# 64-row score matmuls in opposite array halves, and keys moved from SBUF to SBUF

**Profile.** One profiled execution on the slowest core, in us unless ns is written; L12 is line 12 of the kernel. 1 busy time (PEld: TensorE's weight loads), 2 busy tenths in 40 slices (PEclk: granted clock), 3 DMA queues, 4 the chain that ended last, 5 costly groups with the idle time before them and its releaser, 6 DMA issues.

```text
span 500.4 us, 9468 instructions
## 1 busy us (share of the span) xinstructions
PE 360.4 (72%) x3001; PEld 236.1 (47%) x3001; DVE 378.9 (76%) x1216; ACT 261.1 (52%) x526; POOL 159.3 (32%) x351
## 2 busy tenths in 40 slices
PE   0238999999999548999813889999999815950037
PEld 0112566666665335989701246666665403410037
DVE  7699999999973554574346999999999352789892
ACT  1110477767778126334301067777787712699841
POOL 0832234546553277300073334453432010000000
PEclk9999999999999658999965579999999975985559
DMA  8156343233311012145124113221210000000002
GB/s 220 44 143 236 108 111 96 74 97 108 94 45 60 5 57 61 49 174 191 48 63 107 42 44 79 65 63 52 58 45 2 3 1 0 1 0 0 0 2 84
DMA packets 54175, 34.14 MB, mean 68 GB/s; under 512 B 4950, under 2 KB 51030, under 8 KB 54126
## 3 DMA queue, kind: packets, MB, share of 16 engines
q1 hardware_dynamic: 48862, 29.47, 20.1%
q10 hardware_dynamic: 4240, 1.97, 1.6%
q0 software_dynamic: 1024, 2.10, 1.4%
HBM read 16.26 MB, written 10.49 MB: 53 GB/s over the span
## 4 chain that ended last, share of the span: by engine, by line
PE 47%; DVE 20%; issue 13%; ACT 6%; DMA 5%; POOL 5%; SPq 2%; ACTq 1%; POOLq 0%; DVEq 0%
PE ps L755 10%; PE ps L722 8%; PE ps L742 7%; DVE mx L642 6%; PE ps L995 3%; DMA qstack<-mt 3%; PE ps L1207 3%; PE ps L986 3%; PE ps L1201 3%; DVE am L1116 2%; PE ps L792 2%; DVE kstack L1132 1%; PE ps L780 1%; PE ps L818 1%; PE ps L771 1%
## 5 line engine op out<-in xcount | busy, mean ns | idle before, releaser
L642 DVE TENSOR_REDUCE mx<-ps 128x2 f32<-128x512 f32 x256 | 172.8, 686 | 9.4 <-PE ps L742 9.0
L513 ACT ACTIVATE ex<-ps 128x512 f32<-128x512 f32 x256 | 137.8, 603 | 24.5 <-PE ps L722 23.1
L742 PE MATMUL ps<-kstack,qstack 122*128 122x256 bf16 x512 | 95.3, 302 | 13.1 <-DVE mx L642 8.5
L722 PE MATMUL ps<-qstack,kstack 128*128 128x256 bf16 x512 | 80.9, 279 | 4.7 <-ACT ex L513 3.2
L755 PE MATMUL ps<-ex,vpad 128*32 128x256 f32 x1024 | 68.5, 385 | 0.1
L742 PEld LDWEIGHTS ps<-kstack,qstack 122*128 122x128 bf16 x512 | 45.8, 102 | 45.3 <-DVE mx L642 32.8
L722 PEld LDWEIGHTS ps<-qstack,kstack 128*128 128x128 bf16 x512 | 46.5, 100 | 23.7 <-ACT ex L513 11.6
L1207 PE MATMUL ps<-w3t,kstack 128*128 128x128 f32 x96 | 13.2, 309 | 39.0 <-ACT kstack L1088 39.0
L755 PEld LDWEIGHTS ps<-ex,vpad 128*32 128x32 f32 x1024 | 26.7, 109 | 24.8 <-issue 11.1
L490 POOL TENSOR_SCALAR xn<-x,nw,nmr 128x128 f32<-128x128 f32 x32 | 14.1, 447 | 57.4 <-DVE nmr L604 57.1
L1207 PEld LDWEIGHTS ps<-w3t,kstack 128*128 128x128 f32 x96 | 13.0, 224 | 39.9 <-ACT kstack L1088 39.9
(11 more groups left out here) (189 smaller groups left out, 628.0 us busy)
## 6 DMA issues: line engine op xcount, KB each, us to landing
kstack<-kd SPq DMA_DIRECT2D x32, 192.0 KB, 3.0
qstack<-qparts SPq DMA_DIRECT2D x96, 64.0 KB, 2.6
w<-in_L_ffn_W SPq DMA_DIRECT2D x16, 256.0 KB, 3.1
kd<-c SPq DMA_DIRECT2D x6, 512.0 KB, 2.7
kd<-c SPq DMA_DIRECT2D x6, 384.0 KB, 3.6
ot<-xs_d SPq DMA_DIRECT2D x23, 64.0 KB, 1.8
ys_d<-on SPq DMA_DIRECT2D x23, 64.0 KB, 1.6
ctxt<-in_ctx SPq DMA_DIRECT2D x4, 256.0 KB, 6.3
```

What stands on the lines that cost most here:

```text
L513: C.activation(ex[:, n % 4, r, :, :], st_bank[u % 3][:, :].rearrange("p (k q) -> p k q", k=2), ACT.Exp, scale=ISQ).then_inc(sm("exp_done"), 1)
L642: V.reduce_max(mx[:, n % 2, :, r, p], a_bank[u % 3][:, :].rearrange("q (t k) -> q t k", t=2), AX.X).then_inc(sm("red_done"), 1)
L722: last = T.matmul(st_bank[u % 3][:, S * t:S * t + S], kstack[:, b % RING, r, s, P * t:P * t + P], qstack[:, b % RING, s, :], start=(t == 0 ...
L742: last = T.matmul(a_bank[u % 3][:, S * t:S * t + S], qstack[0:MROW, n % RING, p, P * t:P * t + P], kstack[0:MROW, n % RING, r, p, :], star ...
```

**Timings so far.**

- time, median of 3: 502.71 us
- the three runs: 504.11, 501.74, 502.71 us
- span of the profiled execution (first to last instruction; its device time is not listed apart from the three runs): 500.4 us
- TensorE busy: 360.4 us (72%)
- VectorE busy: 378.9 us (76%)
- ScalarE busy: 261.1 us (52%)
- GpSimd busy: 159.3 us (32%)

**Reference program.**

```python
x = x + _L0_xattn_ref(_layernorm(x), ctx, ctx, L0_w_out, L0_b_out)   # keys and values are the context itself
x = x + _L0_ffn_ref(_layernorm(x), Wr, W1, W2)                       # 8 experts, the first choice of each token
x = x + _L1_xattn_ref(_layernorm(x), ctx, ctx, W_Q, b_Q, W_K, b_K, W_V, b_V, W_O, b_O)
x = x + _L1_ffn_ref(_layernorm(x), w_gate, w_up, w_down)             # quantized gated feed-forward
# attention of both layers: 16 heads of 8 dimensions
scores = einsum('bhqd,bhkd->bhqk', qh, kh) / sqrt(8)
out = einsum('bhqk,bhkd->bhqd', softmax(scores, axis=-1), vh)
```

**Change tried.** The key stack loses its head axis: each head of a pair has its own 64 rows (48 of parts, two of the maximum), and a score matmul uses 64-row tiles (62 rows for the maximum), one head per array half. In each step the maximum matmuls of one head and the exponential matmuls of the other, in the opposite half, are issued alternately. The maximum is split into two parts instead of three and moved by two DMAs. Keys go by six copies a batch straight from the split keys in SBUF to the key stack; those of the second layer's first four batches are issued in the expert loop. The key stack is half as large, so the feed-forward's blocks lie elsewhere.

```diff
-SROW = 2 * DK
-SROWS = SLOTS * SROW
-MROW = P - 2 * 3
+SROW = P // (2 * DK)
+KROWS = P // 2
+MROW = KROWS - 2
...
-        kstack = sb("kstack", [P, RING, 2, PAIRS, S], BF16)
+        kstack = sb("kstack", [P, RING, PAIRS, S], BF16)
...
-        mr = sb("mr", [P, TPB, 2, PAIRS])
-        mparts = sb("mparts", [P, TPB, 2, 3, PAIRS], BF16)
-        mt = sb("mt", [2 * 3 * PAIRS, 2, S], BF16)
+        mparts = sb("mparts", [P, TPB, 2, 2, PAIRS], BF16)
+        mt = sb("mt", [2 * 2 * PAIRS, 2, S], BF16)
...
-        neg = ex_flat[0:3 * RING, 0:PAIRS * S // 2].bitcast(BF16)
-        kst_f = kstack[:, :, :, :, :].rearrange("p a b c d -> p (a b c d)").bitcast(F32)
+        neg = sb("neg", [KROWS, S], BF16)
+        kst_f = kstack[:, :, :, :].rearrange("p a b c -> p (a b c)").bitcast(F32)
         qst_f = qstack[:, :, :, :].rearrange("p a b c -> p (a b c)").bitcast(F32)
 
-        kd = [nc.dram_tensor(f"kd{i}", (SROWS, PAIRS, B * S), BF16, kind="Internal").ap() for i in range(2)]
...
-            return ap.rearrange("a (p r d) -> a d r p", r=2, d=DK)
+            return ap.rearrange("a (p j) -> a j p", p=PAIRS)
 
         def as_perm(ap):
-            return ap.rearrange("a (d r p) -> a d r p", r=2, d=DK)
+            return ap.rearrange("a (j p) -> a j p", p=PAIRS)
...
-        def keys_sp(sp, L):
-
-            for i in range(SLOTS):
-                keys_slot_sp(sp, L, i, slice(2 * S if L == 0 else 0, B * S), "kd_stored")
-
-        def keys_slot_sp(sp, L, i, tokens, done):
-
-            chunks = tokens.stop // 512 if tokens.stop > 512 else 1
-            sp.wait_ge(sm("a_k", L), chunks * (1 + L))
-            sp.wait_ge(sm("d_k", L), chunks)
-            sp.dma_start(kd[L][SROW * i:SROW * i + SROW, :, tokens].rearrange("q p t -> (q p) t"), kp[:, K_SLOT[i], tokens]).then_inc(sm(done, L), 16)
+        def keys_sp(sp, L, n):
+
+            sp.wait_ge(sm("a_k", L), (n // 2 + 1) * (1 + L))
+            sp.wait_ge(sm("d_k", L), n // 2 + 1)
+            for i, c in enumerate(K_SLOT):
+                sp.dma_start(kstack[i:P:SROW, n % RING, :, :], kp[:, c, S * n:S * n + S]).then_inc(sm("k_loaded", n % RING), 16)
...
-            for i in (2, 3):
-                G.memset(kst_f[:, 2048 * i:2048 * i + 2048], 0.0).then_inc(sm("kzero"), 1)
+            G.memset(kst_f[:, 2048:4096], 0.0).then_inc(sm("kzero"), 1)
...
-            for i in (0, 1):
-                V.memset(kst_f[:, 2048 * i:2048 * i + 2048], 0.0).then_inc(sm("kzero"), 1)
+            V.memset(neg[:, :], -1.0).then_inc(sm("neg"), 1)
+            V.memset(kst_f[:, 0:2048], 0.0).then_inc(sm("kzero"), 1)
...
-                if L == 0 and (b, s) == (-3, 0):
-                    first_keys_sp(sp)
                 n = b + 3 if b < 0 else b + 2
-                if s == 0 and ok(n) and (b < 0 or n >= 3) and (L == 1 or b >= -2):
+                if s == 0 and ok(n) and (b < 0 or n >= 3) and (L == 0 or n >= RING):
                     if n >= RING:
                         sp.wait_ge(*upto("st_done", L, 16 * (n - RING) + 16))
-                    if L == 1 and n == 0:
-                        sp.wait_ge(*upto("st_done", 0, 16 * B))
-                    if L == 1 or n > 0:
-                        sp.wait_ge(sm("kd_second" if L == 0 and n == 1 else "kd_stored", L), 16 * SLOTS)
-                        for r in range(2):
-                            sp.dma_start(kstack[r:SROWS:2, n % RING, r, :, :], kd[L][r:SROWS:2, :, S * n:S * n + S]).then_inc(sm(f"k_loaded{L}", n % RING), 16)
+                    keys_sp(sp, L, n)
                 n = parts_at(b, s) if b != -1 else 2 if s == 7 else None
                 if n is not None:
                     sp.wait_ge(*upto("q_evac", L, 2 * n + 2))
                     for i, c in enumerate(Q_SLOT):
                         if i == 3:
                             sp.wait_ge(*upto("parts_ready", L, n + 1))
-                        k = SROW * i
-                        sp.dma_start(qstack[k:k + SROW, n % RING, :, :], qparts[:, n % 2, c, :]).then_inc(sm("q_loaded", n % RING), 16)
-                if L == 0 and (b, s) == (-2, 2):
-                    keys_sp(sp, 0)
...
-                    sp.dma_start(qstack[MROW:P, n % RING, :, :], mt[:, n % 2, :]).then_inc(sm("m_loaded", n % 2), 16)
+                    for c in range(2):
+                        sp.dma_start(qstack[MROW + c:P:KROWS, n % RING, :, :], mt[2 * PAIRS * c:2 * PAIRS * c + 2 * PAIRS, n % 2, :]).then_inc(sm("m_loaded", n % 2), 16)
...
-                    m_, r_ = mx[:, n % 2], mr[:, :, :, :]
-                    pl(G.tensor_scalar(mparts[:, :, :, 0, :], m_, 1.0, None, ALU.mult))
-                    pl(G.tensor_tensor(r_, m_, mparts[:, :, :, 0, :], ALU.subtract))
-                    pl(G.tensor_scalar(mparts[:, :, :, 1, :], r_, 1.0, None, ALU.mult))
-                    G.tensor_tensor(mparts[:, :, :, 2, :], r_, mparts[:, :, :, 1, :], ALU.subtract).then_inc(sm("mx_ready"), 1)
+                    pl(G.tensor_scalar(mparts[:, :, 0, :, :], mx[:, n % 2], 1.0, None, ALU.mult))
+                    G.tensor_tensor(mparts[:, :, 1, :, :], mx[:, n % 2], mparts[:, :, 0, :, :], ALU.subtract).then_inc(sm("mx_ready"), 1)
...
-                        C.activation(ex[:, n % 4, r, :, :], st_bank[u % 3][:, :].rearrange("p (k q) -> p k q", k=2), ACT.Exp, scale=ISQ).then_inc(sm("exp_done"), 1)
+                        C.activation(ex[:, n % 4, 1 - r, :, :], st_bank[u % 3][:, :].rearrange("p (k q) -> p k q", k=2), ACT.Exp, scale=ISQ).then_inc(sm("exp_done"), 1)
...
-                if ok(b):
-                    n = 8 * b + s
-                    if s == 0:
-                        pe.wait_ge(*upto("m_loaded", L, 16 * (b // 2 + 1), b % 2))
-                    for r in range(2):
-                        u = 2 * n + r
-                        if u >= 3:
-                            pe.wait_ge(*upto("exp_done", L, u - 2))
-                        for t in range(TPB):
-                            last = T.matmul(st_bank[u % 3][:, S * t:S * t + S], kstack[:, b % RING, r, s, P * t:P * t + P],
-                                            qstack[:, b % RING, s, :], start=(t == 0), stop=(t == 1), skip_group_check=True)
-                        last.then_inc(sm("st_done"), 1)
                 n, p = scores_at(b, s)
-                if ok(n):
-                    if p == 0:
-                        pe.wait_ge(*upto("q_loaded", L, 16 * SLOTS * (n // RING + 1), n % RING))
-                        if L == 0 and n == 0:
-                            pe.wait_ge(sm("k_first"), 32)
-                        elif L == 0:
-                            pe.wait_ge(sm(f"k_loaded{L}", n % RING), 32 * (n // RING + (n % RING > 0)))
-                        else:
-                            pe.wait_ge(sm(f"k_loaded{L}", n % RING), 32 * (n // RING + 1))
-                    for r in range(2):
-                        u = 16 * n + 2 * p + r
-                        if u >= 3:
-                            pe.wait_ge(*upto("red_done", L, u - 2))
-                        if u == 2:
+                if ok(b) and s == 0:
+                    pe.wait_ge(*upto("m_loaded", L, 32 * (b // 2 + 1), b % 2))
+                if ok(n) and p == 0:
+                    pe.wait_ge(*upto("q_loaded", L, 16 * SLOTS * (n // RING + 1), n % RING))
+                    pe.wait_ge(*upto("k_loaded", L, 16 * SLOTS * (n // RING + 1), n % RING))
+                for i in range(2):
+                    ua, ut = 16 * n + 2 * p + i, 16 * b + 2 * s + i
+                    if ok(n):
+                        if ua >= 3:
+                            pe.wait_ge(*upto("red_done", L, ua - 2))
+                        if ua == 2:
                             pe.wait_ge(sm("d_k", 0) if L == 0 else sm("d_v1"), 4)
-                        for t in range(TPB):
-                            last = T.matmul(a_bank[u % 3][:, S * t:S * t + S], qstack[0:MROW, n % RING, p, P * t:P * t + P],
-                                            kstack[0:MROW, n % RING, r, p, :], start=(t == 0), stop=(t == 1), skip_group_check=True)
-                        last.then_inc(sm("a_done"), 1)
+                    if ok(b) and ut >= 3:
+                        pe.wait_ge(*upto("exp_done", L, ut - 2))
+                    for t in range(TPB):
+                        if ok(n):
+                            k = KROWS * i
+                            last = T.matmul(a_bank[ua % 3][:, S * t:S * t + S], qstack[k:k + MROW, n % RING, p, P * t:P * t + P],
+                                            kstack[k:k + MROW, n % RING, p, :], start=(t == 0), stop=(t == 1), skip_group_check=True)
+                            if t == 1:
+                                last.then_inc(sm("a_done"), 1)
+                        if ok(b):
+                            k = KROWS * (1 - i)
+                            last = T.matmul(st_bank[ut % 3][:, S * t:S * t + S], kstack[k:k + KROWS, b % RING, s, P * t:P * t + P],
```

(67 more changed lines are left out.)

**Estimate beforehand.** The prediction took TensorE to set attention's pace by a little, with gains capped by VectorE's idle time. It summed 502.7 - 8 (attentions) - 2 (prologue) + 5 (expert loop) to about 497.7 us; predicted 498 us, range 488 to 508.

**After the run.** The edit cost 4.0% of the run time.

The changed kernel takes 521.54 us (median of 4 runs, 520.39 to 525.78); the kernel before takes 502.76 us beside it. The ratio is 1.040, 95% interval 1.035 to 1.044: slower by some 19 us, outside the predicted range. The profiled execution took 520.39 us, its span is 518.6 us.

What follows compares the result with a forecast made beforehand.

Steps and rivals of the forecast that it cites:

- Four bursts of six key copies in the expert loop cost 5 us: Expert loop: bursts are 15 us and delay the tiles' loads; less lookahead and the old stores' cost, 5 us is added.
- I credit 8 us, because stalls at batch borders and coupled waits stay: Both attentions: of VectorE's some 14 us idle over about 200 us of steady attention, 8 us would be gained.
- TensorE sets attention's pace only by a little, and VectorE caps the gain: Both attentions: both engines nearly full; TensorE's gain is capped by VectorE's idle share, 5 to 9%.
- Opposite halves overlap: Attentions: maximum and exponential matmuls on opposite 64-row halves overlap; halving both score groups frees about 25 us of TensorE.
- The row that the forecast leaned on: Attention profile: the value product's 348 32-column-tile matmuls at 385 ns fill only 23.3 us, taken as evidence of overlap.
- Shorter clears in the prologue, 2 us: Prologue: one of GpSimd's two key clears (3.54 us for both) and one of VectorE's go away, saving about 2 us.
- The stated way to a slower end: Attention gains nothing (little overlap or lower TensorE clock), bursts cost 10 us in full: 510 us; slower by over 0.5%: 0.25.

**Why the prediction was wrong.**

The main cause of the slowdown is the order of SyncE's one DMA queue. The direct key copies need six issues per batch of about 0.63 us each, and at two places they stand ahead of transfers that TensorE will soon wait for. Taking them out of the expert loop's queue alone (same copies, same place, issued by GpSimd) brought the kernel from 521.5 to 508.9 us; issuing those of the attentions five steps earlier alone brought it to 508.2 us; both brought it to 495.1 us, below the 502.3 us of the kernel before. The forecast added -8 us for the attentions, -2 us for the prologue and +5 us for the loop; in the profiled executions these came out as +7.2, -1.7 and +13.2 us.

- **Four bursts of six key copies in the expert loop cost 5 us: mis-sized.** Their length was foreseen (15 us forecast; four bursts of 3.74 to 4.39 us, 15.7 us, measured), their price was not: the loop lost 13.2 us (52.7 to 65.9 us). The forecast took the loads' lookahead off. But behind a burst stands also the store of a finished tile, and there are only two output buffers: VectorE waited 12.5 us for stores instead of 3.1 us, and TensorE in turn for VectorE. TensorE was outside its matmuls 9.2 us of the loop instead of 1.9 us, and its mean granted clock fell from 1.00 to 0.90, so the same 431 matmuls took 57.0 instead of 51.1 us. The two parts, 7.3 and 5.9 us, make the 13.2 us. About 1.2 us of the second part is not the bursts' doing: it was lost in the loop's first 4 us, at a clock of 0.67, before the first burst.
- **"I credit 8 us, because stalls at batch borders and coupled waits stay": this step failed for the changed kernel, since a term was missing.** The six copies were counted in the second layer's expert loop alone. In both attentions they also stand directly ahead of the same batch's six query copies: 3.78 us of issue instead of 1.26 us. TensorE's wait for queries rose from 2.1 to 18.0 us, and the attentions came out 2.9 and 4.3 us longer instead of shorter.
- **The credit of 8 us was too large as well.** It was worked out from VectorE's idle time, some 14 us, but VectorE waited for scores only 9.0 us in the whole kernel before. With both delays removed it still waited 7.0 us (1.4 instead of 3.4 us in the first attention, 5.6 us in the second as before), and in the profiles the attentions were 1.5 and 0.7 us shorter than in the kernel before. By the medians the kernel gained 7.2 us on the one before; with some 2 us of prologue taken off, about 5 us are left for the attentions (an estimate: single profiles of the same code differed by up to 5.4 us in the first attention).
- **TensorE sets attention's pace only by a little, and VectorE caps the gain: right.** With the queue's two delays removed, VectorE's idle time before maxima is 0.0 us in 75 us of the first attention, and TensorE waits for it.
- **Opposite halves overlap: right.** Two 64-row matmuls of 0.28 us, one in each half, start in the same 0.01 us. The Trainium skill, "TensorEngine Tiling (Array Packing)", Key Properties, says that different tiles can run their weight loads and matmuls in parallel; this trace agrees. With the delays removed, putting both kinds into the same half cost 6.9 us (502.1 against 495.1 us), of which the profiled executions show 3.6 us in the attentions. The row that the forecast leaned on was weaker than it looked: matmuls on the whole array also fill less time than their durations add up to (172 of 273 ns, 47 us, fill 26.0 us), though the value product does so far more (348 of 385 ns, 134 us, fill 23.3 us).
- **Shorter clears in the prologue, 2 us: right.** GpSimd clears its part of the key stack in 1.79 instead of 3.54 us, and the first maximum starts at 36.1 instead of 37.8 us.
- **The stated way to a slower end** (halves that hardly overlap or a lower clock, 510 us) was not the main cause. The halves overlap. The granted clock did fall (0.90 in the loop, 0.94 in 320 to 350 us), but for the most part behind waits, and with the waits removed it read 1.00 in both.

The traffic of the copies was not the loop's loss: issued from GpSimd in the same stretch they took as long to land (2.1 us) as from SyncE, and the loop was back at 52.1 us. The Trainium skill, "DMA: Bandwidth & Descriptors", Issuing engines are not separate DMA queues, says that DMAs from several engines share the same DMA engines and that starting them from several engines only saves the sequencer's time to initiate them, "which is usually small relative to the DMA itself". The first part fits the equal landing times. The saved time was not small here, and the measurement decides: 24 issues moved to another queue were worth 12.7 us.

**What to carry to other kernels.**

Before moving traffic to a queue that feeds the critical engine, write down that queue's order around each transfer with a deadline, and add up the issue times ahead of it; the number of issues can matter where bytes and landing times do not. Count this at every place where the new copies run, not only the most visible one, and include stores that free a small ring of buffers. A transfer whose data is long ready belongs in a gap of the queue, or on another engine's queue.

**What the hardware showed that was not expected.**

- The issue time of a DMA does not go with its size: a 64 KB key copy into every eighth partition held SyncE's queue for about 0.63 us (six in 3.75 us), while a 64 KB tile load in the same loop held it for 0.34 us, and each of the 512 KB key stores that the kernel before issued there for 0.37 to 0.39 us. The stride is not the reason alone: in the kernel before, a 64 KB query copy into sixteen neighbouring partitions also held it for 0.60 us (median of 96).
- The waits of the expert loop cost more than half as much again in clock: 7.3 us more outside matmuls, and some 4.7 us more in the same matmuls behind the first burst. Between 228.6 and 232.6 us TensorE was busy 1.83 of 4 us, and the next 4 us ran at a mean granted clock of 0.60; between 244.6 and 248.6 us it was busy 1.19 of 4 us, and the next 4 us ran at 0.50, the lower level, with 21 matmuls; with the copies on GpSimd's queue, stretches of 4 us at 1.00 without a gap held 37 to 39.
- TensorE's clock at the start of the expert loop differs between executions: over the first 4 us it was 0.67 in the profile of the changed kernel, 1.00 in the kernel before and with either or both delays removed, and 0.50 with both removed and both kinds of matmul in the same half. In the two profiles with the low start the key matmuls ahead of the loop had taken 3.67 us, and TensorE had then waited 2.4 us for the first tile's load; in the four others they took 5.45 to 5.98 us, and the wait was 0.3 us at most.
